# Node rows stored twice side by side, turned by one transpose of 128 columns

## The edit

The buffer of node rows holds each tile's 64 columns twice, side by side. The normalization that writes new node rows writes both copies in one operation with broadcast inputs; the last layer writes only once, into tmp_a as before. The turning takes one transpose of the 128 columns of a tile in place of two matmuls. The input's rows stay stored once, since the first layer gets its turned features from memory.

```diff
--- before.py
+++ after.py
@@ -86,7 +86,8 @@
         feat_low = sb("feat_low", [P, N], F32R)
 
         query = sb("query", [P, 2, N], F32R)
-        node_bufs = sb("node_bufs", [P, 2, T, D])
+
+        node_bufs = sb("node_bufs", [P, 2, T * 2 * D])
         mixed = sb("mixed", [P, T, D])
         values = sb("values", [P, T, D])
         tmp_a = sb("tmp_a", [P, T, D])
@@ -128,7 +129,8 @@
         w0_sb, w1_sb, wv_sb = kept_cols("w0"), kept_cols("w1"), kept_cols("wv")
         b1_row, gamma_row, beta_row = kept_cols("b1_row"), kept_cols("gamma_row"), kept_cols("beta_row")
         ba_cols, cos_cols = kept_cols("ba"), kept_cols("cos")
-        nodes = [node_bufs[:, layer % 2] for layer in range(4)]
+        twins = [node_bufs[:, layer % 2].rearrange("p (t k d) -> p t k d", t=T, k=2) for layer in range(4)]
+        nodes = [node_bufs[:, 0, 0:T * D].rearrange("p (t d) -> p t d", t=T)] + [twins[layer][:, :, 0, :] for layer in (1, 2, 3)]
         mask_f = mask[:, :, :].bitcast(FP8)
         held = tmp_b[:, :, :].rearrange("p t d -> p (t d)")
 
@@ -184,7 +186,7 @@
         def begin_sync(sp):
             sp.dma_start(lower_sb, lower_weights).then_inc(lower_landed, 16)
             sp.dma_start(x_rows, x_turned).then_inc(turned_x_landed, 16)
-            sp.dma_start(nodes[0].rearrange("p t d -> p (t d)"), x).then_inc(x_landed, 16)
+            sp.dma_start(node_bufs[:, 0, 0:T * D], x).then_inc(x_landed, 16)
             sp.dma_start(upper_sb, upper_weights).then_inc(upper_landed, 16)
             sp.dma_start(biases_sb, upper_biases).then_inc(upper_landed, 16)
 
@@ -333,9 +335,8 @@
                     pe.wait_ge(row_sems[NODES].added, len(row_of[NODES].groups))
                 feats = features(layer, g)
                 for t in range(GROUP):
-                    for hf in range(2):
-                        mm = pe.matmul(feats[hf * D:(hf + 1) * D, t * P:(t + 1) * P], nodes[layer][:, g * GROUP + t, :],
-                                       ident[:], start=True, stop=True)
+                    both = twins[layer][:, g * GROUP + t].rearrange("p k d -> p (k d)")
+                    mm = pe.transpose(feats[:, t * P:(t + 1) * P], both, ident[:])
                 mm.then_inc(prep_feats[layer], 1)
             elif f == 2:
                 if g >= 2 and layer == LINE:
@@ -491,7 +492,12 @@
         def normalize_nodes(dve, done, at, g, dst):
             tiles = group_tiles(g)
             dve.wait_ge(done, at + 6)
-            dve.tensor_tensor(dst, tmp_a[:, tiles, :], rows_of(root[:, tiles]), ALU.mult).then_inc(done, 1)
+            if dst is None:
+                dve.tensor_tensor(tmp_a[:, tiles, :], tmp_a[:, tiles, :], rows_of(root[:, tiles]), ALU.mult).then_inc(done, 1)
+                return
+            twice = [P, GROUP, 2, D]
+            dve.tensor_tensor(dst, tmp_a[:, tiles, :].unsqueeze(2).to_broadcast(twice),
+                              root[:, tiles].unsqueeze(2).unsqueeze(3).to_broadcast(twice), ALU.mult).then_inc(done, 1)
 
         def back_bank(g):
             return bank(g)[:, 0:QUAD]
@@ -515,7 +521,7 @@
             done, tiles = finished[layer][g], group_tiles(g)
             ta, tb = tmp_a[:, tiles, :], tmp_b[:, tiles, :]
             src, own = mixed[:, tiles, :], nodes[layer][:, tiles, :]
-            new = ta if layer == COSINE else nodes[layer + 1][:, tiles, :]
+            new = None if layer == COSINE else twins[layer + 1][:, tiles]
             back = back_bank(g).rearrange("p (t d) -> p t d", t=GROUP)
             if layer == NODES:
                 if f == 1:
```

## The program it belongs to

```python
# layer 0: graph attention; layer 1: the same with softmax over columns; layer 2: four heads; layer 3: cosine
x = _layernorm(x + _L0_gnn_ref(x, adj, ...), axis=-1)
x = _layernorm(x + _L1_gnn_ref(x, adj, ...), axis=-1)
x = _layernorm(x + _L2_gnn_ref(x, adj, ...), axis=-1)
x = _layernorm(x + _L3_gnn_ref(x, adj, ...), axis=-1)

def _layernorm(x, axis=-1, eps=1e-5):
    m = jnp.mean(x, axis=axis, keepdims=True)
    v = jnp.var(x, axis=axis, keepdims=True)
    return (x - m) / jnp.sqrt(v + eps)

# the third layer, as an example of what needs the features of all nodes
v = jnp.einsum('bnd,hdo->bhno', x, Wv) + bv[None, :, None, :]
q = jnp.einsum('bnd,hdo->bhno', x, Wq) + bq[None, :, None, :]
k = jnp.einsum('bnd,hdo->bhno', x, Wk) + bk[None, :, None, :]
scores = jax.nn.leaky_relu(jnp.einsum('bhno,bhmo->bhnm', q, k) / dk, 0.2)
scores = scores + (-10000000000.0 * (1.0 - edge_index.astype(scores.dtype)))[:, None, :, :]
out = jnp.mean(jnp.einsum('bhnm,bhmo->bhno', jax.nn.softmax(scores, axis=-1), v), axis=1)
return jax.nn.leaky_relu(out, 0.2)
```

## Baseline

| | |
|---|---|
| time, median of 3 runs | 715.81 us (712.91 to 720.27) |
| the profiled execution: time | 712.77 us |
| the profiled execution: span of the slowest core | 711.0 us (cores 706.6 to 711.0) |
| PE, busy (TensorE, matmuls and transposes) | 640.1 us, 90% |
| PEld, busy (its weight loads) | 458.9 us, 65% |
| DVE, busy (VectorE) | 566.1 us, 80% |
| ACT, busy (ScalarE) | 571.3 us, 80% |
| POOL, busy (GpSimd) | 15.9 us, 2% |

### Its profile

The page is one execution under the profiler, slowest core; times in us unless marked ns, Lnnn a source line. Parts: engine busy times, 40 slices in busy tenths (PEclk is TensorE's granted clock), DMA queues, the critical chain, the costliest instruction groups (busy, mean ns, idle before and its releaser), DMA issues.

```text
span 711.0 us, 11535 instructions; the slowest of 8 cores (706.6 to 711.0 us)
## 1 busy us (share of the span) xinstructions
PE 640.1 (90%) x4556; PEld 458.9 (65%) x4556; DVE 566.1 (80%) x1015; ACT 571.3 (80%) x627; POOL 15.9 (2%) x29
## 2 busy tenths in 40 slices
PE   3688896878879999999999999999999998789995
PEld 2666574734357777777777777777777776545542
DVE  2688896789778878778778788878778876699994
ACT  3799994599858987887887788878877873999993
POOL 5100000000000000000000000000000001000000
PEclk9999999689999999999999999999999999999998
DMA  9994000000000000000000000000000000000001
GB/s 173 89 87 36 1 1 1 1 1 1 1 1 0 1 1 1 2 0 1 2 1 1 0 2 1 1 1 1 2 1 1 1 1 1 1 1 0 1 1 30
DMA packets 5141, 8.05 MB, mean 11 GB/s; under 512 B 2464, under 2 KB 2464, under 8 KB 4960
## 3 DMA queue, kind: packets, MB, share of 16 engines
q0 software_dynamic: 2304, 4.20, 7.1%
q1 hardware_dynamic: 2640, 2.66, 1.5%
q10 hardware_dynamic: 144, 0.46, 0.2%
HBM read 19.38 MB, written 0.52 MB: 28 GB/s over the span
## 4 chain that ended last, share of the span: by engine, by line
PE 54%; ACT 9%; DVE 7%; issue 2%; DVEq 0%
PE ps L857 17%; PE ps L840 16%; PE ps L820 8%; PE ps L821 8%; ACT probs L1207 3%; ACT probs L1210 2%; ACT probs_t L1214 2%; PE ps L870 2%; PE ps L1172 2%; DVE folded_in L1306 1%; DVE probs_t L1290 1%; DVE mixed L1306 1%; DVE probs L1018 1%; DVE probs_t L1018 1%; PE ps L337 1%
## 5 line engine op out<-in xcount | busy, mean ns | idle before, releaser
L1029 DVE COPY turned<-ps 128x512 f32<-128x512 f32 x224 | 147.4, 687 | 62.0 <-PE ps L840 61.1
L857 PE MATMUL ps<-turned,node_bufs 128*64 128x256 f32 x1280 | 159.2, 392 | 2.6 <-ACT folded_in L950 2.6
L857 PEld LDWEIGHTS ps<-turned,node_bufs 128*64 128x64 f32 x1280 | 87.8, 139 | 53.2 <-issue 19.3
L820 PE MATMUL ps<-feat_high,query 128*128 128x512 f32 x256 | 106.2, 415 | 0.9 <-DVE query L452 0.3
L821 PE MATMUL ps<-feat_low,query 128*128 128x512 f32 x256 | 100.4, 392 | 0.0
L940 ACT ACTIVATE turned<-ps 128x512 f32<-128x512 f32 x96 | 56.2, 609 | 47.1 <-PE ps L840 47.1
L840 PE MATMUL ps<-ident,probs_t 128*128 128x128 f32 x688 | 90.2, 276 | 2.0 <-ACT probs_t L932 1.3
L840 PEld LDWEIGHTS ps<-ident,probs_t 128*128 128x128 f32 x688 | 76.3, 141 | 22.2 <-ACT probs_t L932 8.3
L840 PE MATMUL ps<-ident,probs 128*128 128x128 f32 x592 | 79.8, 282 | 9.1 <-ACT probs L932 7.8
L932 ACT ACTIVATE probs_t<-probs_t 128x2048 f32<-128x2048 f32 x43 | 86.1, 2003 | 0.0
L840 PEld LDWEIGHTS ps<-ident,probs 128*128 128x128 f32 x592 | 67.9, 144 | 26.4 <-issue 12.2
(11 more groups left out here) (182 smaller groups left out, 917.2 us busy)
## 6 DMA issues: line engine op xcount, KB each, us to landing
mask<-in_adj POOLq DMA_DIRECT2D x16, 256.0 KB, 33.4
probs_t<-in_x_turned SPq DMA_DIRECT2D x1, 1024.0 KB, 11.8
node_bufs<-in_x SPq DMA_DIRECT2D x1, 512.0 KB, 16.2
out<-tmp_a SPq DMA_DIRECT2D x4, 128.0 KB, 2.1
kept_sb<-in_kept ACTq DMA_DIRECT2D x1, 454.0 KB, 4.3
tmp_a<-in_upper SPq DMA_DIRECT2D x1, 256.0 KB, 15.8
tmp_b<-in_lower SPq DMA_DIRECT2D x1, 161.0 KB, 5.0
tmp_b<-in_biases SPq DMA_DIRECT2D x1, 130.0 KB, 19.4
```

Source lines behind the costliest of these rows:

```text
L820: pe.matmul(ps[:, cols], own, feat_high[:, cols], start=True, stop=False)
L857: mm = pe.matmul(ps[half:half + D, O0:O0 + 2 * P], nodes[layer][:, j, :], turned[:, p % 2, j, :], start=(j < 2), stop=(j >= T - 2))
L1029: dve.tensor_copy(turned[:, p % 2, c * GROUP:(c + 1) * GROUP, n % 2 * P:(n % 2 + 1) * P], bank(r.at["turn", n, c]).rearrange("p (a b) -> p ...
```

## Expected

The prediction took chains of short, mutually waiting steps at the three hand-overs to bound the gain: -1.0 us at the first, -1.0 at the second, -0.2 at the third, together -2.2 of 715.8, so 713.6 us, range 709 to 719.

## Measured

About level: a run takes 0.44% more time than it did.

| | before | after |
|---|---|---|
| time, median of 22 runs each, side by side | 714.9 us | 718.59 us |
| ratio after to before, 95% interval | | 1.0044 [1.0032, 1.0057] |
| the profiled execution: time | 712.77 us | 717.93 us |
| the profiled execution: cores | 706.6 to 711.0 us | 704.0 to 716.1 us |

A forecast was written before the change was run, and what follows sets the result against it.

The forecast's parts named there:

- a group gives back 0.44 us: At each hand-over: turning a group of four tiles takes 0.65 us with four transposes instead of 1.09 us.
- the wider write costs 0.28 us: At the hand-overs: VectorE's normalization writes 512 elements instead of 256, 0.69 us instead of 0.41 us.
- the second hand-over gains 1.0 us: Second hand-over: three turnings on the last chain save 0.44 us each, one wider write costs 0.28 us.
- the first gains 1.0 us: First hand-over: two groups taken as binding, about 0.8 + 0.44 us saved, less at most 0.28 us.
- the third 0.2 us: Third hand-over: only the last group is waited for, so -0.44 + 0.28 = -0.2 us.
- durations at the clock of the old rows: Second hand-over: its 1.0 us saving was priced from profiled durations, such as 1.09 us a group before.
- the rest of the span is untouched: Outside the three hand-overs between layers: the change was taken to alter nothing.
- the strongest way to slower: Hand-overs: all twelve wider writes lengthen VectorE's serial chain, 3.4 us, to 719 us; no chance of its own given.
- a lower clock before the second layer could add: Before the second layer: TensorE with less to do, its clock already below full, could add time; no size or chance given.

## Afterwards

### Why the prediction was wrong

**The main cause.** A hand-over is the stretch between two layers in which a group of four tiles is normalized, turned by TensorE, split and multiplied. The change made the turning shorter, 0.66 instead of 1.09 us a group, and with less work there a fall of TensorE's granted clock from 1.00 to 0.50 lasted longer. The costly falls are at the second hand-over. In the kernel before two of eight profiled cores fell there, for 6.8 us; in the changed one three ran 13.7 to 17.1 us at 0.50 and took 15.8 to 16.3 us for the hand-over, where cores at full clock took 13.4. With all of the change kept, four extra transposes a group were added there, behind the signal that releases the other engines. The ratio to the kernel before went from 1.0044 [1.0032, 1.0057] to 0.9988 [0.9971, 1.0005]. Seven of eight cores still fell, but for 3.4 or 6.8 us: the work did not prevent the fall, it ended it.

**Said: a group gives back 0.44 us and the wider write costs 0.28 us.** Right in size. Measured 0.43 us at full clock and 0.27 us.

**Said: the second hand-over gains 1.0 us.** Right at full clock: 14.3 us before, 13.4 us after, so 0.9 us. But only four of eight cores had it, one had 13.7 us, and three took 15.8 to 16.3 us, 1.5 to 2.0 us more than a core at full clock before.

**Said: the first gains 1.0 us, the third 0.2 us.** Not so. The first took 17.4 or 17.5 us on every core, where it had been 16.8 to 18.4, with 23.9 us of low clock in one piece on all eight. There TensorE's longest wait grew from 3.9 to 4.9 us: the shorter turning was followed by a longer wait for VectorE, which writes feat_low, what the rounding to float32r leaves out of the turned features, on all 128 partitions. With every transpose made twice the wait was 4.0 us again. The third took 13.7 us, where it had been 12.6 to 14.3.

**Said: the second hand-over brings 1.0 us, worked out from durations at the clock of the old rows, and the rest of the span is untouched.** This is the step that failed: the clock was taken as given, and its part in the sum was put at nothing. Here it depended on TensorE's work, which the change cut: low for 13.7 to 17.1 us on three cores, and for at most 6.8 us on any with four more transposes a group. On the slowest core the second hand-over took 16.3 us in place of 14.3 on the slowest before, 2.0 us more and not 1.0 less. Low clock also ran on into the next layer: the third layer took 389.9 us there, 388.1 and 388.2 us on the two other cores with a long fall, and 387.5 or 387.6 us on the rest and in the kernel before.

**Said: the strongest way to slower is the wider write, 12 times on VectorE's chain, 719 us; a lower clock before the second layer could add.** The time, 718.59 us, came close to that figure by chance, for another reason. With the wide write in and the old turning back the kernel took 715.04 us, ratio 1.0015 [0.9997, 1.0032]. That the clock before the second layer was below full is in the trace of the kernel before, on its slowest core, 5, at 0.75 and 0.91 in two stretches of 5 us of the first hand-over:

```profile
120.00:125.00 5.00, 2.83 (x14) 1.80 (x16) 4.11 (x12) 3.01 (x7) 0.00 (x0) 0.75 0.00 0
125.00:130.00 5.00, 4.49 (x44) 3.54 (x40) 3.06 (x10) 2.69 (x6) 0.00 (x0) 0.91 0.00 0
```

The seven others fell there too, by the clock records, each for 3.4 to 10.2 us in one piece. That less work for TensorE there could add time was the author's supposition, which no run had shown then. The later runs show, at the first hand-over, 23.9 us of low clock on all eight cores with the shorter turning; with the transposes doubled there alone, 13.6 to 20.4 us, as in the kernel before. The hand-over took 17.4 or 17.5 us with the shorter turning, and with the doubled one 16.6 to 17.0 us on seven cores and 18.1 on the eighth. So the clock was named, but as an addition without a price, and at the first hand-over; the larger cost was at the second, where every profiled core before was at full clock or low for 6.8 us.

**Also missing: the slowest core counts.** The mean core went only from 709.6 us, in a series of the kernel before beside the experiments, to 710.3 us; the mean of the slowest went from 712.7 to 716.2 us. The first layer ends at 110.2 to 115.9 us, by core, in the kernel before and at 111.2 to 114.6 in the changed one. In the changed kernel's profile a late core that also stayed low set the time: the slowest was the one with the latest first layer, 114.6 us, and the longest fall, 17.1 us. Over its 22 runs the slowest core had a mean clock of 0.950 or less in 14.

**It is the amount of work, not its kind.** With each transpose of the node rows made twice in place the kernel took 715.3 us, ratio 1.0008 [0.9991, 1.0026]. With one ordinary matmul of that doubled length in place of each it took 715.64 us, ratio 1.0006 [0.9983, 1.0028]. Had transposes held the clock less than matmuls do, the doubled ones would have left the loss, at the expected 718.5 to 720.5 us, and they did not. By what rule the clock falls and comes back is not shown. The traces show that with the extra work at the second hand-over falls ended after 3.4 or 6.8 us, and that in the changed kernel cores that run the same program took 13.4 to 16.3 us for the same steps.

**What stays open.** With the transposes doubled at the first hand-over alone the ratio was 1.0035 [1.0014, 1.0055] at a median of 715.93 us, and 8 of 80 cores had a mean clock of 0.950 or less, against 40 of 176 in the changed kernel and 0 of 168 in the runs of the kernel before beside it. That a part of the loss stays fits the second hand-over, where the work was as in the changed kernel. That it seems smaller would say that the first matters too, perhaps by when the second begins; how much is not settled, nor is a cost of the wide write of up to 0.3%. Why a fall starts on one core and not on another is not shown.

### What to carry to other kernels

Before you take work from TensorE in a stretch where it and other engines wait for each other in turn, read the granted clock there, on every core: work taken away can keep the clock low for longer and cost more than it gives back, as it did here on three of eight profiled cores, 15.8 to 16.3 us for the second hand-over where cores at full clock took 14.3 before. Where the time is that of the slowest of eight cores, price what the change does to the tail; the mean core moved by 0.7 us here and the slowest by 3.5. A doubled useless operation is a cheap test: if the kernel gets faster with it, look at the clock.

### What was not expected of the hardware

Useless work helped: doubling every transpose, 4 more a group in each of three hand-overs, took the kernel from a ratio of 1.0044 to 1.0008. Low clock, once there, lasted while TensorE was 4.00 of 4.00 us busy by the profile: on the slowest core the stretch from 212 to 216 us is at 0.50. Who falls was not to be read from how busy a stretch was: from 196 to 200 us a core that kept full clock had 1.90 us busy of 4, and the slowest, which fell, had 2.33, though the two were not at the same step then.
